# Scores of a cross-attention in two sets of banks, POOL powers for the roots, other orders, and no filler in the attention

**Trace summary.** How to read it: one execution, slowest core, us unless ns; L and a number is a source line. 1 busy time by engine, 2 the same in 40 slices (tenths; PEclk the granted TensorE clock), 3 DMA queues, 4 the chain that set the end, 5 groups by cost and what they waited for, 6 DMA issues and landing times.

```text
span 90.9 us, 2087 instructions
## 1 busy us (share of the span) xinstructions
PE 69.6 (77%) x616; PEld 51.5 (57%) x619; DVE 51.1 (56%) x173; ACT 47.7 (52%) x118; POOL 40.2 (44%) x71
## 2 busy tenths in 40 slices
PE   4996955999499987608996678999969699997000
PEld 1364433667376754103432557999959599996000
DVE  0016669758377269993160473776871878876100
ACT  0523555564688651738302598787881797632000
POOL 6004600001100003744057778678778777857720
PEclk9999999579999999975579999999999999999975
DMA  1999999920000000023201122110100000100000
GB/s 15 314 298 437 397 440 440 425 101 0 0 0 0 11 4 0 0 82 105 57 0 33 30 55 48 35 44 18 50 1 25 26 29 18 48 24 0 1 0 0
DMA packets 4664, 8.20 MB, mean 90 GB/s; under 512 B 906, under 2 KB 3732, under 8 KB 4400
## 3 DMA queue, kind: packets, MB, share of 16 engines
q1 hardware_dynamic: 3120, 6.53, 19.0%
q0 software_dynamic: 960, 1.07, 4.9%
q10 hardware_dynamic: 576, 0.50, 1.9%
HBM read 7.50 MB, written 1.52 MB: 99 GB/s over the span
## 4 chain that ended last, share of the span: by engine, by line
PE 41%; DVE 13%; ACT 11%; DMA 10%; issue 9%; POOL 6%; DVEq 3%; ACTq 2%; SPq 1%; POOLq 0%
PE ps L910 12%; PE ps L902 9%; DMA xs<-in_x 6%; PE ps L734 5%; PE ps L779 3%; DMA zl<-token_rows,idx 3%; PE ps L758 3%; DVE nm L491 3%; PE ps L795 3%; ACT pay L381 2%; DVE sh L494 2%; POOL out L287 2%; DVEq L719 2%; ACT t L407 2%; DVE st L457 2%
## 5 line engine op out<-in xcount | busy, mean ns | idle before, releaser
L279 POOL DMA_INDIRECT zl<-token_rows,idx x15 | 15.5, 1032 | 8.5 <-DVE idx L659 4.3
L734 PE MATMUL ps<-filler 128*128 128x512 bf16 x44 | 14.8, 494 | 4.7 <-POOL nmr L262 3.3
L287 POOL DMA_INDIRECT out<-fin,idx x15 | 15.1, 1007 | 5.5 <-issue 4.3
L910 PE MATMUL ps<-w2s,hts 128*128 x120 | 16.0, 277 | 1.1 <-issue 0.8
L902 PE MATMUL ps<-zts,w1c 128*128 128x128 f32 x120 | 16.1, 277 | 0.8 <-DVE zts L679 0.8
L910 PEld LDWEIGHTS ps<-w2s,hts 128*128 128x128 f32 x120 | 14.5, 192 | 1.6 <-issue 1.6
L902 PEld LDWEIGHTS ps<-zts,w1c 128*128 128x128 f32 x120 | 14.6, 191 | 1.3 <-DVE zts L679 1.0
L687 DVE TENSOR_TENSOR hs<-ps,pbs 128x512 f32<-128x512 f32 x15 | 10.2, 683 | 4.0 <-issue 2.1
L413 ACT ACTIVATE hts<-hs 128x512 f32<-128x512 f32 x15 | 9.3, 621 | 5.0 <-DVE hs L687 3.6
L734 PEld LDWEIGHTS ps<-filler 128*128 128x128 bf16 x46 | 5.0, 119 | 11.3 <-issue 4.4
L400 ACT COPY w1c<-w1s 128x512 f32 x15 | 9.2, 613 | 3.7 <-PE ps L902 3.6
(11 more groups left out here) (128 smaller groups left out, 96.8 us busy)
## 6 DMA issues: line engine op xcount, KB each, us to landing
w1s<-in_w SPq DMA_DIRECT2D x1, 2048.0 KB, 11.4
w2s<-in_w SPq DMA_DIRECT2D x1, 2048.0 KB, 15.8
xts<-in_xt SPq DMA_DIRECT2D x2, 256.0 KB, 5.0
xs<-in_x SPq DMA_DIRECT2D x2, 256.0 KB, 6.0
b2b<-in_b SPq DMA_DIRECT2D x1, 512.0 KB, 6.8
token_rows<-pay SPq DMA_DIRECT2D x1, 393.0 KB, 4.1
zl<-token_rows,idx POOLq DMA_INDIRECT x15, 2.5
out<-fin,idx POOLq DMA_INDIRECT x15, 2.2
```

The costliest lines, as they stand in the source:

```text
L279: nc.gpsimd.indirect_dma_start(out=zl[:, n % LANES, :], out_offset=None, in_=rows, in_offset=bass.IndirectOffsetOnAxis(ap=idx[:, n:n + 1], ...
L287: nc.gpsimd.indirect_dma_start(out=out_rows, out_offset=bass.IndirectOffsetOnAxis(ap=idx[:, n:n + 1], axis=0), in_=fin[:, n, :], in_offset ...
L734: mm(ps[:, bank, :], filler[:, 0:P], filler[:, :], start=True, stop=True)
L910: last = mm(ps[:, 4 + par, 0:D], hts[:, par, c * P:(c + 1) * P], w2s[:, bass.ds(e, 1), c * D:(c + 1) * D].rearrange("p a n -> p (a n)"), s ...
```

**Timings so far.**

| | before |
|---|---|
| median of 3 runs | 92.2 us (92.06 to 93.05) |
| the profiled execution, its own time | 92.7 us |
| its span in the profile | 90.9 us |
| PE busy in the span | 69.6 us (77%) |
| DVE busy | 51.1 us (56%) |
| ACT busy | 47.7 us (52%) |
| POOL busy | 40.2 us (44%) |
| PE on filler, 44 products | 14.8 us |

**Task.**

```python
x = x + xattn(layernorm(x), ctx)          # causal mask: row q sees keys k <= q of 32
#   q, k, v = x @ Wq.T, ctx @ Wk.T, ctx @ Wv.T; softmax(q k / sqrt(8)) v; @ Wo.T + bo
f = layernorm(x)
expert = argmax(f @ centroids.T, axis=1)
alpha = sigmoid(sum(f * centroids[expert]))
h = (f - mean(f)) * rsqrt(var(f) + 1e-5) * gamma[expert] + beta[expert]
y = f + relu(h @ W1[expert].T + b1[expert]) @ W2[expert].T + b2[expert]
x = x + alpha * y + (1 - alpha) * f
```

**Change tried.** Scores of even and odd tiles go into two sets of two banks, with 8 heads in each bank (64 partitions x 256 columns a product, in place of 32 x 128). PE makes the scores of up to three tiles ahead, and the products of x with the identity for the residual move out of `project` into `residual`. The inverse square roots are one power on POOL, in place of Ln and Exp on ACT and one Newton step on POOL, and they come in three parts instead of two. The head masks `vmask` and `heads` arrive with another load. DVE takes one and a half of the last two copies of turned tiles from ACT. The six filler products in the attention go; behind the attention there are 6 + 6 + 2 + 12 in place of 6 + 4 + 5 + 3 + 14, and PE no longer waits there for the last roots.

```diff
-PA = dict(wk=0, ctx=128, hmask=192, vmask=196, wv=200, heads=328)
-PA_W = 360
-PB = dict(wo=0, wot=128, cen=256, gam=264, bet=272, b1=280, bo=312)
-PB_W = 313
+PA = dict(wk=0, ctx=128, hmask=192, wv=200)
+PA_W = 328
+PB = dict(wo=0, wot=128, cen=256, gam=264, bet=272, b1=280, bo=312, vmask=313, heads=317)
+PB_W = 349
...
+ROOTS = ((0, 3), (3, 6), (6, 8))
+HH = H // 2
+KH = P // 2
...
+        hmask = pas[:, PA["hmask"]:PA["hmask"] + HH]
+        vmask = pbs[:, PB["vmask"]:PB["vmask"] + HC]
+        heads = pbs[:, PB["heads"]:PB["heads"] + KV]
...
-        kblk = sb("kblk", [P, B, HC, KV])
+        kblk = sb("kblk", [P, B, HH, KV])
...
         def mixed(n):
-            bank = 4 if n < 6 else n - 6
+            bank = 0 if n == NT - 1 else 4
             return ps[:, bank, 0:P], ps[:, bank, P:2 * P]
+
+        def turned(n, cols):
+            bank = 1 if n == NT - 1 and cols.start else TURNED
+            return ps[:, bank, cols]
...
-            def refine(out, u, rough, steps):
-
-                link(nc.gpsimd.tensor_tensor(steps[0], rough, rough, ALU.mult))
-                link(nc.gpsimd.tensor_tensor(steps[1], steps[0], u, ALU.mult))
-                link(nc.gpsimd.tensor_scalar(steps[2], steps[1], -0.5, 1.5, ALU.mult, ALU.add))
-                return nc.gpsimd.tensor_tensor(out, rough, steps[2], ALU.mult)
-
-            pool.wait_ge(s_pb, 16)
-            for b in range(B):
+            def to_minus_half(out, u):
+
+                power = half[:, 0:1]
+                if len(u.shape) == 3:
+                    power = power.unsqueeze(1)
+                return nc.gpsimd.tensor_tensor(out, u, power.to_broadcast(list(u.shape)), ALU.pow)
+
+            def scale_of(b):
+                t = slice(b * TB, (b + 1) * TB)
+                pool.wait_ge(s_ve, b + 1)
+                to_minus_half(rs[:, t], ve[:, t]).then_inc(s_rs, 1)
+
+            def add_bo(b):
+                pool.wait_ge(s_pb, 16)
                 pool.wait_ge(s_xt[b], 16)
                 nc.gpsimd.tensor_tensor(xtb[:, b * T:(b + 1) * T], xts[:, b * T:(b + 1) * T],
                                         pbs[:, PB["bo"]:PB["bo"] + 1].to_broadcast([P, T]), ALU.add).then_inc(s_xb, 1)
-                t = slice(b * TB, (b + 1) * TB)
-                pool.wait_ge(s_rough, b + 1)
-                refine(rs[:, t], ve[:, t], rough[:, t], [newton[:, k, t] for k in range(3)]).then_inc(s_rs, 1)
-
-            for k, (first, end) in enumerate(PARTS):
-                t = slice(first, end)
-
-                pool.wait_ge(s_u2, k + 1)
-                link(nc.gpsimd.tensor_scalar(less[:, t], mv2[:, t, 0], -1.0, None, ALU.mult))
-                pool.wait_ge(s_rough2, k + 1)
...
-                refine(r2[:, :, t], u2[:, :, t], rough2[:, :, t], [newton2[:, j, :, t] for j in range(3)]
-                       ).then_inc(s_r2, 1)
-                pool.wait_ge(s_r2, k + 1)
+
+            def roots(j):
+
+                t = slice(*ROOTS[j])
+                pool.wait_ge(s_u2, j + 1)
+                nc.gpsimd.tensor_scalar(less[:, t], mv2[:, t, 0], -1.0, None, ALU.mult)
+                link(to_minus_half(r2[:, :, t], u2[:, :, t]))
                 nc.gpsimd.tensor_tensor(nmr[:, t], less[:, t], r2[:, 1, t], ALU.mult).then_inc(s_nmr, 1)
+
+            def columns(k):
+
+                t = slice(*PARTS[k])
+                pool.wait_ge(s_oh, k + 1)
                 link(nc.gpsimd.tensor_tensor(sd2[:, t], u2[:, 1, t], r2[:, 1, t], ALU.mult))
+                nc.gpsimd.tensor_copy(pay[:, t, D + 1], mv2[:, t, 0])
                 link(nc.gpsimd.tensor_tensor(ratio[:, t], r2[:, 0, t], sd2[:, t], ALU.mult))
-                nc.gpsimd.tensor_copy(pay[:, t, D + 1], mv2[:, t, 0])
                 nc.gpsimd.tensor_tensor(pay[:, t, D + 2], r2[:, 0, t], mx[:, t], ALU.mult)
                 nc.gpsimd.tensor_tensor(pay[:, t, D], ratio[:, t], sd2[:, t], ALU.add).then_inc(s_paya, 1)
+
+            pool.wait_ge(s_half, 1)
+            scale_of(0)
+            add_bo(0)
+            add_bo(1)
+            scale_of(1)
+            roots(0)
+            roots(1)
+            columns(0)
+            roots(2)
...
-            def scale_of(b):
-                t = slice(b * TB, (b + 1) * TB)
-                act.wait_ge(s_ve, b + 1)
-                nc.scalar.activation(lve[:, t], ve[:, t], ACT.Ln).then_inc(s_lve, 1)
-                act.wait_ge(s_lve, b + 1)
-                nc.scalar.activation(rough[:, t], lve[:, t], ACT.Exp, scale=-0.5).then_inc(s_rough, 1)
-
-            scale_of(0)
 
@@ -332,11 +342,11 @@
-            def copy_pt(n):
+            def copy_pt(n, cols=slice(0, C * P)):
                 act.wait_ge(s_t, n + 1)
                 if n >= 2:
                     act.wait_ge(s_o, n - 1)
-                nc.scalar.copy(pt[:, n % 2, :], ps[:, TURNED, :]).then_inc(s_pt, 1)
+                nc.scalar.copy(pt[:, n % 2, cols], turned(n, cols)).then_inc(s_pt, 1)
...
             weigh(0)
+            copy_pt(0)
+            weigh(1)
             act.wait_ge(s_q, 3)
             nc.scalar.copy(qs[:, T:], ps[:, 6, :]).then_inc(s_qs, 1)
-            copy_pt(0)
-            weigh(1)
-            for n in range(NT - 2):
-                copy_pt(n + 1)
-                if n + 2 == TB:
-                    scale_of(1)
-                weigh(n + 2)
+            log_sums(0)
+            invert(0)
+            for n in range(1, 6):
+                copy_pt(n)
+                weigh(n + 1)
                 log_sums(n)
                 invert(n)
-            log_sums(6)
-            copy_pt(7)
-            invert(6)
-
-            def roots(k):
-
-                act.wait_ge(s_u2, k + 1)
-                t = slice(*PARTS[k])
-                nc.scalar.activation(lu2[:, :, t], u2[:, :, t], ACT.Ln).then_inc(s_lu2, 1)
-                act.wait_ge(s_lu2, k + 1)
-                nc.scalar.activation(rough2[:, :, t], lu2[:, :, t], ACT.Exp, scale=-0.5).then_inc(s_rough2, 1)
-
-            def make_z(k, tiles):
-
-                act.wait_ge(s_nmr, k + 1)
-                for n in tiles:
+            weigh(7)
+            copy_pt(7, slice(0, 2 * P))
+            for n in (6, 7):
+                log_sums(n)
+                invert(n)
+
+            def make_z(j):
+
+                act.wait_ge(s_nmr, j + 1)
+                for n in range(*ROOTS[j]):
                     last = nc.scalar.activation(pay[:, n, 0:D], y_of(n)[:, 0:D], ACT.Identity,
                                                 scale=r2[:, 1, n:n + 1], bias=nmr[:, n:n + 1])
-                last.then_inc(s_za, 1)
-
-            log_sums(7)
-            invert(7)
-            roots(0)
-            make_z(0, range(NT - 2))
-            roots(1)
-            make_z(1, range(NT - 2, NT))
+                return last
+
+            act.wait_ge(s_u2, 2)
+            make_z(0)
+            make_z(1).then_inc(s_za, 1)
+            make_z(2).then_inc(s_za, 1)
...
+                dve.wait_ge(s_pb, 16)
...
-            score = ps[:, 0:C, 0:P].rearrange("p c (h k) -> p c h k", k=KV)
-
             def shift(n):
 
+                first = 2 * (n % 2)
+                score = ps[:, first:first + 2, 0:HH * KV].rearrange("p c (h k) -> p c h k", k=KV)
                 dve.wait_ge(s_s, n + 1)
-                nmn = nm[:, n, :].rearrange("p (c h) -> p c h", c=C)
+                nmn = nm[:, n, :].rearrange("p (c h) -> p c h", c=2)
                 link(nc.vector.tensor_reduce(nmn, score, X, ALU.max, negate=True))
                 if n >= 3:
                     dve.wait_ge(s_exp, n - 2)
-                nc.vector.tensor_tensor(sh[:, n % 3, :, :].rearrange("p (c h) k -> p c h k", c=C), score,
-                                        nmn.unsqueeze(3).to_broadcast([P, C, HC, KV]), ALU.add).then_inc(s_sub, 1)
+                nc.vector.tensor_tensor(sh[:, n % 3, :, :].rearrange("p (c h) k -> p c h k", c=2), score,
+                                        nmn.unsqueeze(3).to_broadcast([P, 2, HH, KV]), ALU.add).then_inc(s_sub, 1)
+
+            def copy_pt(n, cols=slice(0, C * P)):
+                dve.wait_ge(s_t, n + 1)
+                dve.wait_ge(s_o, n - 1)
+                nc.vector.tensor_copy(pt[:, n % 2, cols], turned(n, cols)).then_inc(s_pt, 1)
...
-            def variances2(k):
-                t = tiles(k)
+            def variances2(j):
+                t = slice(*ROOTS[j])
                 nc.vector.tensor_scalar(u2[:, 0, t], mv2[:, t, 1], EPS, None, ALU.add)
                 nc.vector.tensor_scalar(u2[:, 1, t], mv2[:, t, 1], 1.0 + EPS, EPS * EPS, ALU.mult,
                                         ALU.add).then_inc(s_u2, 1)
...
+            shift(1)
             spread_v()
-            shift(1)
+            shift(2)
+            apply(0)
             stats(1)
-            shift(2)
+            shift(3)
             variances(1)
-            for n in range(3, NT):
+            apply(1)
+            stats2(0)
+            for n in range(4, 7):
                 shift(n)
-                apply(n - 3)
-                if n >= 4:
```

(172 more changed lines are left out.)

**Effect.** Run time went down by 6.7%.

The changed kernel takes 86.22 us in the median of 4 runs (85.92 to 86.8), the kernel before, on the same chip, 92.37 us (92.06 to 93.05, 4 runs). The ratio is 0.9333, with a 95% interval of 0.9258 to 0.9407: 6.2 us less. The executions of one kernel spread over up to 4 us with the old order of the attention, so the ratios leave out those more than 1.5% above the fastest of their kernel, while medians and ranges are of all.

What follows compares the result with a forecast made beforehand. The prediction took the attention to be bound by DVE freeing score banks before PE's next scores; 92.2 - 3.7 - 3.8 = 84.7 us, plus 0.3 us for 256-column scores and a clock dip, gave 85.0 us, range 82.5 to 88.0.

Steps and rivals of the forecast that it cites:

- 3.7 + 3.8 us: The two predicted savings: 3.7 us inside the attention and 3.8 us behind it, taken from 92.2 us.
- the late scale: In the attention: the second half's scale comes late through ACT and four POOL steps, before the maximum at 25.18 us.
- the lowered clock: In the attention: part of the excess over 2.10 us per tile lies in a stretch at a granted clock of 0.72.
- the wait and most of the filler go, 3.8 us saved: Behind the attention: PE waits for the last roots until 41.27 us, then runs 3.59 us of filler; 3.8 us saved.
- a second path: Behind the attention: the table's last rows, leaving ACT at 42.05 us, should leave about 4 us sooner with earlier roots.
- one POOL power replaces the Ln, the Exp and four POOL steps: In the attention: one POOL power replaces these steps, whose late scale was part of the excess; no separate size given.
- two sets of score banks take PE's scores out of the ring: In the attention: with two bank sets PE's scores leave the ring; DVE and ACT remain, each about 2 us per tile.
- the ring: In the attention: DVE's maximum and subtraction free the score banks, only then PE makes the next scores, and DVE waits.
- all tiles at 2.10 us, 3.7 us saved: In the attention: the mean spacing of the maxima falls from 2.63 to 2.10 us over seven intervals, saving 3.7 us.
- The way to a slower kernel: In the attention: without filler PE stays at half clock, 3.4 us per tile, 5.4 us more, giving 93.8 us; slower 0.04.

**Why the prediction was right or wrong.**

**The time.** Forecast were 85.0 us, 82.5 to 88.0, and faster; measured were 86.22 us, from 92.37. Direction and range held. Both terms of the sum were too large: 3.7 + 3.8 us were summed. The gain behind the attention came by another mechanism than the one named. In the attention the second set of score banks, which was to carry the gain, carried none of it to the last tile; the late scale and the lowered clock, which the prediction also named, account for it. Part of the closeness is luck: 0.6 us came between the last maximum and the one-hot operands (13.60 to 12.97 us), where the prediction had no term.

**The main cause.** The normalized rows reach the table sooner, because their roots come in three parts computed earlier. The first gather starts 5.86 us sooner (40.63 against 46.49 us), and from there to the end both kernels need 44.4 us. Of the 5.86 us, 3.1 lie between the one-hot operands and the gather (5.61 to 2.51 us), because the first part of the rows leaves for the table at 34.66 in place of 39.33 us, from roots whose first part begins at 29.4 us. The last write is issued 0.7 us ahead of the operands in place of 1.4 us behind them (37.41 against 38.12, 42.24 against 40.88) and takes 2.2 us in place of 3.1: together 2.9 of the 3.1 us; the other 0.2 us is that the indices came last before. In the old kernel with powers for its roots, the change to three parts computed earlier brought 2.7 us of this distance (5.47 to 2.78 us).

The other 2.76 us lie before the operands (40.88 to 38.12 us). The old attention, with nothing changed but the roots and in an execution whose clock stayed full, had its operands at 38.15 us, so this gain needs no new attention. There 1.5 us are the second half's layernorm scale, moved from ACT's queue to POOL, 0.7 us a clock that did not fall (the interval between the fourth and fifth maximum was 2.90 us at the lowered clock and 2.17 us at full clock), and most of the rest a second maximum 0.3 us earlier; the first maximum alone says little, since it varied from 7.5 to 9.1 us over the executions of the old attention.

With exactly these roots and the new part behind the attention, but the old attention, the kernel took 86.28 and 86.55 us in the two executions in which the mean granted clock was that of the changed kernel, 0.96, where the changed kernel took 86.09 to 86.8 us. What the new attention brings is the clock: in the other two executions the old one took 87.39 and 89.25 us.

**Step: "the wait and most of the filler go, 3.8 us saved".** This failed as a mechanism, and by 0.7 us in size. PE did wait for the last roots and then run 3.59 us of filler, at half clock (0.50 from 40 to 44 us). But the gather needs the indices and the table, and the table's last write landed only 0.2 us ahead of the indices (about 45.3 and 45.51 us). With PE's wait and filler cut alone, the indices came 3.4 us sooner and the gather only 0.5 us (ratio 0.986, 0.971 to 1.000). Conversely, with early roots and PE's old wait and filler put back, the kernel took 86.67 us and its indices were ready at 39.29 us, against 39.34; its filler ran at full clock. The prediction did name the table's rows as a second path, and that they would leave earlier; its error was to take PE's wait for the gain and the table for a mere condition. What decides is when the roots are known: the wait was a wait for them too.

**Step: "one POOL power replaces the Ln, the Exp and four POOL steps".** Right for the attention. With this replacement alone, in two parts, the median was 89.57 us beside 92.54 us (ratio 0.972, 0.958 to 0.987), and the gap before the seventh maximum from 3.59 to 2.10 us. It did so by leaving ACT's queue, not by being short: the power of 4 elements per partition takes 1.02 us, as long as the four POOL steps that it replaces (22.13 to 23.16 us), but it ended at 17.07 us. Behind the attention the power of 12 elements takes 2.29 us, and the distance to the gather stayed at 5.36 us; two parts gave nothing there even with PE's filler cut (5.47 us). Only three parts in their earlier order brought it to 2.5 to 2.8 us.

**Step: "two sets of score banks take PE's scores out of the ring"; all tiles at 2.10 us, 3.7 us saved.** The mechanism failed and the term was too large: the last maximum starts 2.1 us sooner (25.15 against 27.28); the pitch fell from 2.63 to 2.39 us, so 1.65 us in place of 3.7. I took the pitch of the last two old tiles and held PE for free. But at that pitch PE was already almost fully busy (3.98 of 4.00 us from 24 to 28 us), and the new scores, 64 rows by 256 columns, take 0.63 us a tile where the old ones took 0.48; PE's pieces sum to 2.29 us a tile. PE is busy 3.95 of 4.00 us from 20 to 24 us, so it has no room for 2.10 us a tile; the path from the sums through ACT and DVE to the next projection is nearly as long, and which of the two sets the pace was not tested. DVE moreover waits for tile 0's sums before its fourth maximum, which starts 4.24 us behind the third. With the scores made to wait again for each subtraction, the fourth to the last maximum took 9.32 us in place of 9.26, and the first gather came 0.69 us later. So the second set of banks helps the first tiles alone. The old attention, with powers for its roots and at full clock, had its last maximum at 24.61 us, 0.5 us sooner than the new one.

**The way to a slower kernel: PE at half clock without its filler.** It did not happen. The clock was 1.00 through the changed attention, where PE has hardly a gap: 4.00 of 4.00 us busy from 12 to 16 us, where the old order had 1.98. It was 1.00 there in all three profiled kernels with the new order, and fell in four of the five with the old one. The six filler products had not held the clock up before: with them it was 0.57 from 16 to 20 us. The price put on this way was also too low: the prediction took 0.82 of 2.10 us as PE's work in an old tile, but its pieces from one maximum to the next (25.11 to 27.28 us) fill the whole 2.1 us at full clock.

**What to carry to other kernels.**

When a wait looks costly, list everything that the next stage needs, and when each piece lands; where two of them landed within 0.2 us of each other, making one 3.4 us sooner gave 0.5 us. Work that comes late because it stands in a busy engine's queue is worth moving even to a slower engine, and splitting it so that the first part starts early can be worth more than making it shorter. Before assuming a tile's best pitch for all tiles, sum each engine's work per tile in the new form: the engine freed from waiting may be the next bound. And where executions differ in the granted clock, compare those with the same clock, or a change that only steadies the clock looks like one that shortens the work.

**What the runs showed of the hardware.**

**The clock's fall is not fixed by the program.** Two kernels with the same attention code, the kernel before with powers for its roots (two parts), once with and once without PE's shorter part behind the attention, are busy on PE for the same time from 12 to 16 us. Their tables by stretch, first the one with PE's old part:

```profile
12.00:16.00 4.00, 1.98 (x28) 1.20 (x27) 3.83 (x13) 2.38 (x4) 0.00 (x0) 1.00 1.00 426
16.00:20.00 4.00, 3.53 (x64) 2.60 (x64) 3.28 (x7) 2.62 (x8) 1.02 (x1) 1.00 0.64 270
```

and the one with the new part, which begins only much later:

```profile
12.00:16.00 4.00, 1.98 (x20) 1.31 (x24) 3.83 (x12) 2.15 (x4) 0.45 (x1) 0.92 1.00 430
16.00:20.00 4.00, 4.00 (x52) 2.69 (x56) 2.33 (x5) 2.26 (x5) 1.02 (x1) 0.50 0.68 287
20.00:24.00 4.00, 4.00 (x49) 3.08 (x42) 2.52 (x6) 2.08 (x6) 0.00 (x0) 0.72 0.00 0
```

PE was busy 1.98 of 4.00 us in both; in the first the clock stayed at 2.4 GHz, in the second it went to 1.2 GHz, and the operands were ready at 38.15 and 40.69 us, 2.5 us apart. The Trainium skill, page "TensorE: Matmul & The Clock Gate", section "What's actually happening", says that the window in which activity is judged runs free and does not reset when a kernel starts. The traces fit this but do not show it. The two executions above were not alike up to 12 us: from 8 to 12 us PE was busy 4.00 us in the first and 3.16 us in the second. A closer pair is the kernel before and the second one: from 12 to 16 us PE was busy 0.63, 0.42, 0.74 and 0.19 us of each microsecond in the one and 0.58, 0.47, 0.69 and 0.24 in the other, yet in the one the clock was still 1.00 from 15 to 16 us, and in the other already 0.69. The three kernels with the new attention were steady there: 1.00 in each of their profiled executions.

**A power on POOL costs by the element.** It took 1.04, 1.34 and 2.29 us for 4, 6 and 12 elements per partition (for 4 elements up to 1.18 us in other executions), about 0.16 us for each further element ((2.29 - 1.04) / 8 = 0.156), while POOL's sum of 512 elements per partition took 1.03 us. For 12 elements the old way, Ln, Exp and four POOL steps, was shorter: 1.75 us from 34.98 to 36.73 us.
